# Row selection in two halves, gathers placed beside scoring and projection, and feed-forward results added back inside the next norm

**Profile.** How to read it: one execution, slowest core, us unless ns; L and a number is a source line. 1 busy time by engine, 2 the same in 40 slices (tenths; PEclk the granted TensorE clock), 3 DMA queues, 4 the chain that set the end, 5 groups by cost and what they waited for, 6 DMA issues and landing times. The chain is left out here.

```text
span 2640.9 us, 52223 instructions
## 1 busy us (share of the span) xinstructions
PE 2194.7 (83%) x14633; PEld 1717.0 (65%) x14634; DVE 2017.6 (76%) x3289; ACT 1737.4 (66%) x4879; POOL 1433.3 (54%) x1412
## 2 busy tenths in 40 slices
PE   4406687673999999999999999999999999767773
PEld 2304576562677777777777777777677777656663
DVE  6816775304899999999999899999899999665554
ACT  2105321452788888888888888888788888225552
POOL 2240442462566666666666566666566666425552
PEclk9657665796999999999999999999999999768997
DMA  7311113112122222222222222222122222321114
GB/s 227 108 38 64 33 33 105 31 43 63 45 69 62 61 71 60 61 72 60 62 70 60 61 60 70 62 60 71 50 72 60 65 68 60 92 48 37 39 37 114
DMA packets 145985, 173.12 MB, mean 66 GB/s; under 512 B 31440, under 2 KB 98128, under 8 KB 145872
## 3 DMA queue, kind: packets, MB, share of 16 engines
q1 hardware_dynamic: 127472, 150.15, 21.2%
q0 software_dynamic: 8192, 16.87, 2.5%
q10 hardware_dynamic: 10208, 4.66, 0.6%
HBM read 53.07 MB, written 17.87 MB: 27 GB/s over the span
## 5 line engine op out<-in xcount | busy, mean ns | idle before, releaser
L1877 POOL TENSOR_TENSOR attend_weights<-attend_weights,attend_scales 128x512 f32<-128x512 f32 x1024 | 1037.1, 1045 | 575.2 <-DVE attend_scales L1794 575.2
L1772 DVE TENSOR_REDUCE attend_maxima<-attend_psL 128x16 fp32r<-128x1024 f32 x512 | 624.4, 1220 | 100.5 <-PE attend_psL L1687 100.5
L1788 DVE TENSOR_REDUCE attend_sums<-attend_weights 128x16 f32<-128x1024 f32 x512 | 618.8, 1209 | 0.1
L1840 ACT ACTIVATE attend_turned<-attend_psT 128x512 f32<-128x512 f32 x1024 | 555.2, 596 | 8.3 <-PE attend_psT L1706 7.6
L1706 PE MATMUL attend_psT<-consts,attend_weights 128*128 128x128 f32 x4096 | 532.2, 273 | 0.8 <-POOL attend_weights L1877 0.8
L1706 PEld LDWEIGHTS attend_psT<-consts,attend_weights 128*128 128x128 f32 x4096 | 478.7, 140 | 66.5 <-POOL attend_weights L1877 1.3
L1720 PE MATMUL attend_psA<-attend_turned,attend_value_ring 128*64 128x256 f32 x4096 | 498.7, 385 | 0.8 <-ACT attend_turned L1840 0.8
L1833 ACT ACTIVATE attend_weights<-attend_psL,attend_maxima 128x64 f32<-128x64 f32 x2048 | 448.1, 330 | 53.2 <-DVE attend_maxima L1772 53.2
L1686 PE MATMUL attend_psL<-attend_key_ring,attend_q_high 128*128 128x512 f32 x1024 | 431.6, 422 | 12.8 <-issue 11.2
L1687 PE MATMUL attend_psL<-attend_key_ring,attend_q_low 128*128 128x512 f32 x1024 | 405.1, 396 | 0.0
L1720 PEld LDWEIGHTS attend_psA<-attend_turned,attend_value_ring 128*64 128x64 f32 x4096 | 271.6, 136 | 154.7 <-issue 43.5
(11 more groups left out here) (322 smaller groups left out, 2529.7 us busy)
## 6 DMA issues: line engine op xcount, KB each, us to landing
attend_key_ring<-keys SPq DMA_DIRECT2D x512, 128.0 KB, 2.3
attend_value_ring<-values SPq DMA_DIRECT2D x128, 256.0 KB, 2.5
select_xbuf<-in_x_dram SPq DMA_DIRECT2D x16, 1024.0 KB, 5.3
select_emb<-L_attn_video_embeds_dram ACTq DMA_DIRECT2D x16, 256.0 KB, 4.0
values_gates<-project_vg SPq DMA_DIRECT2D x8, 512.0 KB, 2.6
retain_vg<-values_gates SPq DMA_DIRECT2D x8, 512.0 KB, 3.4
moe2back_back<-result SPq DMA_DIRECT2D x8, 512.0 KB, 7.3
normed<-moe2route_normed SPq DMA_DIRECT2D x4, 520.0 KB, 8.8
```

Source lines behind the costliest of these rows:

```text
L1772: dve.tensor_reduce(maxima[:, both, :].rearrange("p j v -> p (j v)"), psL[:, both, :].rearrange("p j (v f) -> p (j v) f", f=FR), X, ALU.ma ...
L1788: dve.tensor_reduce(sums[:, both, :].rearrange("p j v -> p (j v)"), weights[:, both, :].rearrange("p j (v f) -> p (j v) f", f=FR), X, ALU. ...
L1840: act.activation(turned[:, parity, :, h, t, :], psT[:, j % 2, :].rearrange("p (k q) -> p k q", k=SUB), ACT.Copy).then_inc(turned_copied, 1)
L1877: pool.tensor_tensor(w, w, scales[:, s, :, None].to_broadcast([P, VC, FR]), ALU.mult).then_inc(normalised, 1)
```

**Timings so far.**

| what | before |
| --- | --- |
| median of 3 runs | 2640.58 us (2638.74 to 2647.1) |
| profiled execution | 2642.92 us, its span 2640.9 us |
| VectorE busy, 0 to 60 us / 60 to 100 us | 36.52 / 38.91 us |
| VectorE, TensorE, ScalarE busy, 140 to 170 us | 0.00 / 0.00 / 0.00 us |
| GpSimd busy, 140 to 170 us | 22.68 us |
| busy over the span: TensorE / VectorE / ScalarE / GpSimd | 83% / 76% / 66% / 54% |

**Reference program.**

```python
scores = einsum('bsd,d->bs', x, W[0]) + b[0]
_, top_idx = top_k(scores.reshape(B, S // 128, 128), 16)      # 256 blocks
h = take_along_axis(x, (top_idx + offsets).reshape(B, -1)[:, :, None], axis=1)
h = h + retention(layernorm(h))        # latent projections, decayed linear attention
h = h + experts_top1(layernorm(h))     # 8 experts, 128 -> 512 -> 128
h = h + cross_attention(layernorm(h), video_embeds)   # 64 texts against 128 videos, 2 heads
h = h + experts_top2(layernorm(h))
```

**Modification.** A chunk is now 16 tokens of one set, still 1 MB, so that chunks 0 to 7 score set 0 and 8 to 15 set 1. The rows of set 0 are chosen after chunk 7, make their way through DRAM, and GpSimd starts four gathers behind each of its products for chunks 9, 11, 13 and 15. The rows of set 1 make the way through DRAM at the start of retention, and their 16 gathers stand between the norm's roots on GpSimd, four per batch; batches 4 to 7 wait for their own four. Keys and values of a chunk are stored one chunk later, and the first score comes ahead of the wait for the attention weights. The retention weights are loaded at the end of selection's load queue into tiles that outlive it. The block that added the first experts' results is gone: the cross attention's norm loads them in 8 parts and GpSimd adds each part ahead of the norm of its batch. The copy of the identity for the attention moves there too.

```diff
 def select_and_project(nc, a, K):
-        CT = 8
-        TURNS = BLOCK // CT // 4
+        CT = 16
+        CHUNKS = 2 * BLOCK // CT
+        TURNS = CHUNKS // 4
+        HALF = CHUNKS // 2
...
+                for c in range(CHUNKS):
+                    if c >= 4:
+
+                        sp.wait_ge(chunks_reduced, c - 1)
+                    load(c)
+                    if c == HALF + 3:
+                        sp.wait_ge(rows_chosen, 1)
+                        sp.dma_start(K.rows_dram.rearrange("(f p r) -> f p r", p=P, r=TOP)[0], K.rows[:, 0]).then_inc(rows_out, 16)
+                        sp.wait_ge(rows_out, 16)
+                        sp.dma_start(K.rowidx[:, 0:G // 2], K.rows_dram.rearrange("(g p) -> p g", p=P)[:, 0:G // 2],
+                                     allow_slow_non_contiguous=True).then_inc(rows_back, 16)
+                late = K.ret_weights_in
+                sp.dma_start(K.hd[:], everywhere(a["L0_attn_head_decay"], H0)).then_inc(late, 16)
...
             @block.gpsimd
-                pool.wait_ge(rows_back, 16)
-                for g in range(G):
-                    pool.indirect_dma_start(K.hidden[:, g, :], None, a["x"].rearrange("b s d -> (b s) d"),
-                                            bass.IndirectOffsetOnAxis(ap=rowidx[:, g:g + 1], axis=0)).then_inc(K.gathered, 16)
-                pool.wait_ge(K.gathered, 16 * G)
+                for c in range(1, CHUNKS, 2):
+
+                    pool.wait_ge(x_in[c % 4], (c // 4 + 1) * 16)
+                    pool.wait_ge(chunks_reduced, c + 1)
+                    pool.tensor_tensor(prod[:, 1], xbuf[:, c % 4], wtok[:, None, :].to_broadcast(per_token), ALU.mult).then_inc(odd_products, 1)
+                    if c > HALF:
+                        if c == HALF + 1:
+                            pool.wait_ge(rows_back, 16)
+                        for g in range((c - HALF - 1) * 2, (c - HALF + 1) * 2):
+                            gather_rows(pool, a, K, g, K.gathered)
...
             @block.vector
+                for c in range(CHUNKS):
+                    score(c)
+                    if c == 0:
+                        dve.wait_ge(weights_in, weights_landed)
+                        steps.mark(dve.tensor_scalar(K.bq2[:], K.bq2[:], LOGIT_SCALE, None, ALU.mult))
+                    if c % HALF == HALF - 1:
+                        choose(c // HALF)
+                    if c >= 1:
+                        keys_and_values(c - 1)
+                keys_and_values(CHUNKS - 1)
...
 def retention(nc, a, K):
                 @block.gpsimd
-                    norm.roots(pool, K)
+                    for b in range(B):
+                        norm.batch_root(pool, K, b)
+                        if 1 <= b <= B // 2:
+                            if b == 1:
+                                pool.wait_ge(rows_back, 16)
+                            late = b + B // 2 - 1
+                            for g in range(late * TB, (late + 1) * TB):
+                                gather_rows(pool, a, K, g, K.gathered_late[b - 1])
...
 def cross_attention(nc, a, K):
+                @block.sync
+                def _(sp):
+                    tokens = K.result_dram[1][SPARE:SPARE + N, :].rearrange("(g p) d -> p g d", p=P)
+                    for b in range(B):
+                        part = slice(b * TB, (b + 1) * TB)
+                        sp.dma_start(back[:, part, :], tokens[:, part, :]).then_inc(back_in[b], 16)
...
                 @block.gpsimd
-                    norm.roots(pool, K)
+                    def add_rows(b):
+                        part = slice(b * TB, (b + 1) * TB)
+                        pool.wait_ge(back_in[b], 16)
+                        pool.tensor_tensor(K.hidden[:, part, :], K.hidden[:, part, :], back[:, part, :], ALU.add).then_inc(rows_added, 1)
+
+                    norm.roots(pool, K, add_rows)
```

More of the change, by code:

```diff
@@ L138, in __init__, with until_attention, sb @@
         self.hidden = sb("hidden", [P, G, D])
+        self.gathered_late = [ctx.enter_context(nc.semaphore(f"gathered_late{i}")) for i in range(B // 2)]
+        self.ret_weights_in = ctx.enter_context(nc.semaphore("ret_weights_in"))
+        self.rows_dram = nc.dram_tensor("chosen_rows", [N], U32).ap()
+        self.normed_dram = {k: nc.dram_tensor(f"normed{k}", [N, w], F32).ap() for k, w in ROW.items()}
+        self.result_dram = {k: nc.dram_tensor(f"result{k}", [SPARE + k * N, D], F32).ap() for k in SLOT_TILES}
+    def until_attention(self, nc, ctx):
+        def sb(n, s, d=F32):
+            return ctx.enter_context(nc.sbuf_tensor(n, s, d))
         self.keys = sb("keys", [P, H1 * KEYS], F32R)
@@ L144, in __init__ @@
         self.bo_all = sb("bo_all", [P, D])
[L145 to L149, removed]
+        self.rows = sb("rows", [P, 2, TOP], U32)
+        self.rowidx = sb("rowidx", [P, G], U32)
+        self.wc = sb("ret_wc", [P, 2, LAT])
+        self.wall = sb("ret_wall", [P, QKV + D])
+        self.wp = sb("ret_wp", [P, D])
+        self.lnw, self.memw = sb("ret_lnw", [P, 1]), sb("ret_memw", [P, 1])
+        self.qkw, self.hd, self.temp = sb("ret_qkw", [P, 2, DH0]), sb("ret_hd", [P, H0]), sb("ret_temp", [P, 1])
     def const(self, name):
@@ L193, in __init__, with roots, batch_root, batches @@
         self.steps, self.square_ready, self.root_ready = sem("norm_steps"), sem("square_ready"), sem("root_ready")
-    def roots(self, pool, K):
+    def roots(self, pool, K, before=None):
+        if before:
+            before(0)
         for b in range(B):
[L197 to L201, removed]
+            if before and b + 1 < B:
+                before(b + 1)
+            self.batch_root(pool, K, b)
+    def batch_root(self, pool, K, b):
+        part = slice(b * TB, (b + 1) * TB)
+        pool.wait_ge(self.square_ready, b + 1)
+        inverse_root(pool, K, self.root[:, part], self.square[:, part]).then_inc(self.root_ready, 1)
+    def batches(self, dve, hidden, rows, ready, ring=B, used=None, after=None, before=None):
         for b in range(B + 1):
             if b < B:
+                if before:
+                    before(b)
                 for g in range(b * TB, (b + 1) * TB):
@@ L224, in batches, with gather_rows @@
                 after(b)
+def gather_rows(pool, a, K, g, semaphore):
+    pool.indirect_dma_start(K.hidden[:, g, :], None, a["x"].rearrange("b s d -> (b s) d"),
+                            bass.IndirectOffsetOnAxis(ap=K.rowidx[:, g:g + 1], axis=0)).then_inc(semaphore, 16)
 def select_and_project(nc, a, K):
@@ L230, in select_and_project @@
         sb, ps, sem = allocators(nc, ctx, "select")
-        CT = 8
-        TURNS = BLOCK // CT // 4
-        xbuf = sb("xbuf", [P, 4, 2, CT, D])
-        prod = sb("prod", [P, 2, 2, CT, D])
+        CT = 16
+        CHUNKS = 2 * BLOCK // CT
+        TURNS = CHUNKS // 4
+        HALF = CHUNKS // 2
+        xbuf = sb("xbuf", [P, 4, CT, D])
+        prod = sb("prod", [P, 2, CT, D])
         wtok = sb("wtok", [P, D])
@@ L240, in select_and_project @@
         besti = sb("besti", [P, 2, TOP], U32)
-        rows = sb("rows", [P, 2, TOP], U32)
-        rowidx = sb("rowidx", [P, G], U32)
         wraw = sb("wraw", [P, 5, D])
@@ L263, in select_and_project @@
         weights_landed = 16 * (7 + 2 * H1 + 1 + 2)
-        x_chunks = a["x"].rearrange("b (k t) d -> (b k) (t d)", t=BLOCK).rearrange("(f p) n -> p f n", p=P)
+        x_chunks = a["x"].rearrange("b (k t) d -> (b k) (t d)", t=BLOCK).rearrange("(f p) n -> f p n", p=P)
         emb_rows = a["L1_attn_video_embeds"].rearrange("v f d -> (v f) d").rearrange("(t p) d -> p t d", p=P)
         ident = K.const("ident")
-        per_token = [P, 2 * CT, D]
+        per_token = [P, CT, D]
         with nc.Block() as block:
@@ L275, in _ @@
                 sp.dma_start(btok[:], everywhere(a["L0_tok_b"], 1)).then_inc(consts_in, 16)
[L277 to L293, removed]
+                def load(c):
+                    f, own = c // HALF, slice(c % HALF * CT * D, (c % HALF + 1) * CT * D)
+                    sp.dma_start(xbuf[:, c % 4].rearrange("p t d -> p (t d)"), x_chunks[f, :, own]).then_inc(x_in[c % 4], 16)
@@ new lines, in _ @@
+                late = K.ret_weights_in
+                sp.dma_start(K.hd[:], everywhere(a["L0_attn_head_decay"], H0)).then_inc(late, 16)
+                for side in range(2):
+                    half = slice(side * LAT, (side + 1) * LAT)
+                    sp.dma_start(K.wc[:, side], a["L0_attn_Wc"]).then_inc(late, 16)
+                    sp.dma_start(K.wall[half, 0:3 * D], a["L0_attn_Wqkv"]).then_inc(late, 16)
+                    sp.dma_start(K.wall[half, 3 * D:4 * D], a["L0_attn_Wg"]).then_inc(late, 16)
+                    sp.dma_start(K.wall[half, 4 * D:QKV + D], a["L0_attn_Wreso"]).then_inc(late, 16)
@@ new lines, in _ @@
+                sp.dma_start(K.wp[:], a["L0_attn_Wp"]).then_inc(late, 16)
+                sp.dma_start(K.lnw[:], column(a["L0_attn_ln_w"])).then_inc(late, 16)
```

(159 more changed lines are left out.)

13 lines of the change are left out of this document (1 added, 12 removed).

**Predicted.** VectorE was taken to bound the kernel up to the choice of rows, followed by a serial stretch without arithmetic. Terms of 52 + 7 + 9 - 2 + 5.5, about 71 us, gave 2570 us, 8 times in 10 between 2550 and 2590.

**After the run.** Change in run time: -2.8%.

| | before | after |
| --- | --- | --- |
| median | 2638.5 us (10 runs) | 2563.99 us (9 runs) |
| ratio, 95% interval | 1 | 0.9715 (0.9702 to 0.9729) |
| profiled execution, its span | 2642.92 us, 2640.9 us | 2562.98 us, 2561.2 us |
| granted clock over the span | 0.897 | 0.905 |

The kernel is faster by 2.85%, 74.5 us by the medians. One of the nine executions took 7233.07 us; it counts in the median and not in the ratio.

A forecast was written before the change was run, and what follows sets the result against it.

The forecast's parts named there:

- The serial stretch: Between the choice of rows and retention: VectorE's 62.9 us of idling would shrink to about 10 us, a gain near 52 us.
- Scoring ahead of the wait for the attention weights: At the start: about 7 us gained, part of it because VectorE's first product then meets no GpSimd product.
- The second half of scoring: Gathers between GpSimd's products let VectorE's product meet them less: about 3 us in each of three pairs, say 9 us.
- The late gathers between the norm's roots: In retention: 16 gathers, 20 us on GpSimd, hold back the norm's roots and may cost 2 us in the projection.
- The results added back in the norm: Cross attention's norm starts after one part's load and add, not four quarters: 6.5 us gained, 5.5 in the sum.
- GpSimd's adds may eat 1: In the cross attention's norm: GpSimd's adds may take 1 us of the 6.5 us gained by the earlier start.
- The way to end slower that was named: Scoring and projection: all 32 gathers some 2.6 us longer beside VectorE, 83 us lost, 2653 us; slower by over 0.3%: 0.02.

**Why the prediction was right.**

The forecast was 2570 us, between 2550 and 2590, and the time is 2563.99 us. The main cause was named: the serial stretch between the choice of rows and retention's norm, in which VectorE did nothing for 62.88 us, was taken apart. It went from 64.4 to 4.8 us. With all 32 gathers put back in series ahead of the norm, the norm started 44.1 us later and the ratio to the kernel before rose from 0.9715 to 0.9891, 46 us (give or take 5.6 us); with only the retention weights loaded late again the norm started 11.95 us later and the ratio was 0.9776. 44.1 and 11.95 us come to 56 of the 59.6 us, though the two were not undone in one run. The terms one by one:

- The serial stretch was to give 52 us and gave 59.6. The step was mis-sized: about 10 us were to stay of it, of them 5 us for GpSimd's last four gathers and 4 us for the change of blocks. The gathers were all started by 113.9 us, before the last choice ended at 117.5, and the change of blocks took 0.8 us (VectorE's last keys and values end at 120.03 us, the next block's first load is issued at 120.77).
- Scoring ahead of the wait for the attention weights was to give 7 us, and the eighth chunk's sum ended 7.05 us earlier. The size was right, but a reason given for it was misread: VectorE's first product met none of GpSimd's before either (2.29 us in both kernels). By the traces it is the third chunk's product that escapes (2.28 us instead of 5.16); the second chunk's sum (2.3 us) now stands ahead of the wait for the first keys, and the keys and values of one chunk (1.4 us) are put off past this point.
- The second half of scoring was to give 9 us, because gathers would push GpSimd's products apart from VectorE's, 3 us in each of three pairs of chunks. This step was wrong. The kernel gained 2.4 us there, and with no gather beside scoring the rows were chosen at 117.03 us instead of 117.52. GpSimd had 8.2 us of idle time in each pair of chunks; about 7 us of gathers fit into it, its product started when VectorE's sum released it (in the first of the pairs some 0.2 us later), and VectorE's product still took 5.6 to 5.9 us behind it. One product did meet none, that of the ninth chunk (2.28 us instead of 5.58), but it did so without gathers too: the first choice of rows had held VectorE until GpSimd's product was over. Most of these 3.3 us went to the choice itself, whose last step took 2.4 us longer beside that product. With the keys and values of one chunk (1.4 us), which moved out of this stretch, that comes near the 2.4 us; none of it was tried alone.
- The late gathers between the norm's roots were to cost 2 us. The projection took 70.41 us from the norm's first statistics to the next block's first load, against 73.02 us before, and 70.95 and 72.41 us in two kernels whose gathers all stood ahead of the norm. No cost shows beyond such differences; why the projection is a little shorter than before is not settled.
- The results added back in the norm were to give 5.5 us and gave 1.55 (from the first load of the results to the first key load, 36.77 us before and 35.22 after). The early start was there, 7.3 us of it. "GpSimd's adds may eat 1" was mis-sized: they ate 5.7, because VectorE's scaling waits behind each add, 2.05 us instead of 1.11 in six of eight batches. With the adds moved to VectorE the scaling was back at 1.11 us and the same distance was 31.59 us, in one execution.

The terms that were too high, 9 and 5.5 us, and those that were too low, 52 us and the 2 us of loss, nearly cancel: the sum was 71 us and the medians give 74.5. That it came so close is in part luck. The way to end slower that was named, all 32 gathers 2.6 us longer beside VectorE's work, did not come: three of them took 1.9 us longer, in idle time of GpSimd. The two profiled executions are 79.7 us apart; 4.4 us of that arise in the second experts' stage, whose instructions are the same, and are not claimed for the change. The long attention stage is untouched: 1625.2 us in both, from its first key load to the first load of the second experts.

**What to carry to other kernels.**

A stretch in which only one engine issues transfers was worth nearly its whole length here, 59.6 of 64.4 us, once the transfers found a place beside other work; look for idle time of the issuing engine in the stages on both sides, and split the work that decides on the transfers so that half of them can start there. Transfers that fitted into idle time did not quicken the stage that took them: do not count a second gain for it. Before an add is moved to a helping engine, look which instruction of the bound engine will start next to it: here an add of 0.69 us on VectorE was cheaper than one of 1.25 us on GpSimd that was meant to be nearly free and held up VectorE's scaling by 0.94 us.

**What the runs showed of the hardware that was not expected.**

GpSimd and VectorE held each other up in pairs of instructions that were not expected to meet. The timelines of the changed kernel's VectorE and GpSimd show two of them.

```profile
62.94 4.55 POOL L342 TENSOR_TENSOR select_prod<-select_xbuf,select_wtok 128x2048 f32<-128x2048 f32 x1 [8.19 <-DVE select_scores L366]
...
64.54 0.28 DVE L389 FIND_INDEX8 select_besti<-select_best,select_rest 128x8 uint32<-128x128 f32 x1
64.86 2.66 DVE L391 TENSOR_SCALAR rows<-select_besti,consts 128x16 uint32<-128x16 uint32 x1
```

The last step of the first choice, 16 elements per partition, took 2.66 us and ended at 67.52 us, just as GpSimd's product ended at 67.49; the same step of the second choice, beside no GpSimd work, took 0.23 us. The searches ahead of it ran beside the same product at 0.28 us, undisturbed. The scaling in the cross attention's norm looks like the same case (2.05 us beside GpSimd's add, 1.11 without). The statistics of that norm stood beside such an add only in the first batch (546.18 us), and took 0.87 us there as elsewhere.

The other way round, the first gather behind each of GpSimd's last three products took 2.86 us instead of 0.94: started at 94.61 us, it ended at 97.47, 0.86 us after VectorE's product (90.98 + 5.63 = 96.61); the other two such pairs, at 81.91 and 107.33 us, ended 0.86 and 0.85 us after it too. The Trainium skill's page "SBUF — State Buffer" says in the section "Who interferes with whom" that a VectorE instruction with two SBUF inputs contends with a GpSimd instruction that reads SBUF, and in its summary of rules for kernel authors that the one issued second is held up until the first is done. The trace agrees: VectorE's product, 2.28 us alone, took 5.63 us, of which 2.14 us lie behind the end of GpSimd's (94.47 us). The first of these sections reports, of VectorE's tensor_tensor, that a transfer issued by GpSimd was not stalled by it. Here an indirect one was: 2.86 us against 0.94. Whether reading its list of rows from SBUF is what makes it wait was not tried.

The second experts' stage, from its first load to the first load of its results, took 348 to 351 us in the four kernels run on one chip and 340 and 336 us in the traces of the kernels before and after, taken at another time, with the same instructions. That is most or all of the 12.75 us between the two medians of the kernel before (2651.25 and 2638.5 us), and why the runs are compared by their ratios and not by their times. What makes the stage longer there is not known.
